# Second attention of a decoder: scores as three products of high and low parts

### Which function is being tuned?

```python
    x = x + _L0_attn_ref(_layernorm(x), ...)                 # first attention
    x = x + _L0_xattn_ref(ctx_1024, _layernorm(x), ...)      # cross attention
    x = x + _L0_ffn_ref(_layernorm(x), ...)                  # second attention, then experts
    ...
def _L0_ffn_ref(x, ...):                                     # B, S, D = 4, 256, 128
    xn = _ln(x, ln1_g, ln1_b)
    q, k, v = jnp.split(xn @ Wqkv + bqkv, 3, axis=-1)        # 16 heads of 8
    scores = jnp.einsum('bqhd,bkhd->bhqk', q, k) / jnp.sqrt(8.0)
    attn = jax.nn.softmax(scores, axis=-1)                   # over all 256 keys
    ctx = jnp.einsum('bhqk,bkhd->bqhd', attn, v).reshape(b, s, d)
    x = x + ctx @ Wo + bo
    ...
```

### Which lines change?

In the second attention alone, the keys and queries are split once into a float32r copy (high) and what the copy leaves (low). GpSimd places the high and the low part of each head's queries with two multiplications, and each score product becomes three float32r products that add up in PSUM: high with high, high with low, low with high. ScalarE writes the keys twice, VectorE makes one copy and two differences more for each half of the tokens. The new tiles share memory with tiles that are not in use at that time.

```diff
+        with ... nc.sbuf_tensor("k_high", [P, NT * P], f32r) as k_high, nc.sbuf_tensor("k_low", [P, NT * P], f32r) as k_low:
+        with ... nc.sbuf_tensor("qm_high", [P, HG, T], f32r) as qm_high, ...
+                nc.sbuf_tensor("q_high", [P, NT * P], f32r) as q_high, nc.sbuf_tensor("q_low", [P, NT * P], f32r) as q_low:
+        qm_low = z_high[:, :].rearrange("p (j t) -> p j t", j=HG)
...
-                self.causal, self.clip = causal, clip
+                self.causal, self.clip, self.split = causal, clip, not causal
+                self.k_split = sem(f"{tag}_k_split") if self.split else None
...
# TensorE, scores of one head
+                        if a.split:
+                            out, of, heads = bank[j][:, u * T:u * T + keys], bass.ds(b * T, keys), slice(u * P, (u + 1) * P)
+                            mm(out, qm_high[:, j, heads], k_high[:, of], start=True, stop=False)
+                            mm(out, qm_high[:, j, heads], k_low[:, of], start=False, stop=False)
+                            last = mm(out, qm_low[:, j, heads], k_high[:, of], start=False, stop=True)
+                            continue
...
# ScalarE, for each half of the tokens
-                    activation(kT[:, h * BANK:(h + 1) * BANK], bank[4 + h][:, :], ACT.Identity, bias=bias_k)\
-                        .then_inc(a.k_ready, 1)
+                    half = slice(h * BANK, (h + 1) * BANK)
+                    last = activation(kT[:, half], bank[4 + h][:, :], ACT.Identity, bias=bias_k)
+                    if a.split:
+                        activation(k_high[:, half], bank[4 + h][:, :], ACT.Identity, bias=bias_k).then_inc(a.k_split, 1)
+                    else:
+                        last.then_inc(a.k_ready, 1)
...
# VectorE, for each half of the tokens
-                    v.tensor_scalar(qT[:, h * BANK:(h + 1) * BANK], bank[2 + h][:, :], bias_q, scale_q,
-                                    ALU.add, ALU.mult).then_inc(a.qv_ready, 1)
+                    part = slice(h * BANK, (h + 1) * BANK)
+                    last = v.tensor_scalar(qT[:, part], bank[2 + h][:, :], bias_q, scale_q, ALU.add, ALU.mult)
+                    if a.split:
+                        link(last)
+                        link(v.tensor_copy(q_high[:, part], qT[:, part]))
+                        last = v.tensor_tensor(q_low[:, part], qT[:, part], q_high[:, part].bitcast(f32), ALU.subtract)
+                    last.then_inc(a.qv_ready, 1)
+                    if a.split:
+                        dve.wait_ge(a.k_split, h + 1)
+                        v.tensor_tensor(k_low[:, part], kT[:, part], k_high[:, part].bitcast(f32), ALU.subtract)\
+                            .then_inc(a.k_ready, 1)
                     aside(h)
...
# GpSimd, one head
-                        pool.tensor_tensor(qm[:, j, :], qT[:, bass.ds(b * T, T)],
-                                           headmask[:, bass.ds(g * HG + j, 1)].broadcast_to([P, T]), ALU.mult)\
-                            .then_inc(a.qm_ready, 1)
+                        alone = headmask[:, bass.ds(g * HG + j, 1)].broadcast_to([P, T])
+                        if a.split:
+                            pool.tensor_tensor(qm_high[:, j, :], q_high[:, bass.ds(b * T, T)].bitcast(f32), alone, ALU.mult)
+                            pool.tensor_tensor(qm_low[:, j, :], q_low[:, bass.ds(b * T, T)].bitcast(f32), alone, ALU.mult)\
+                                .then_inc(a.qm_ready, 1)
+                        else:
+                            pool.tensor_tensor(qm[:, j, :], qT[:, bass.ds(b * T, T)], alone, ALU.mult)\
+                                .then_inc(a.qm_ready, 1)
```

More of the change, by code:

```diff
@@ L130, in decoder @@
             pass
+        with nc.sbuf_tensor("before_split", [P, 2 * NC * P], f32), nc.sbuf_tensor("k_high", [P, NT * P], f32r) as k_high, \
+                nc.sbuf_tensor("k_low", [P, NT * P], f32r) as k_low:
+            pass
         kx = kvx[:, 0:NC * P]
@@ L168, in decoder @@
             pass
+        QM, LIMITED = 2 * NT * P + NT * D, 2 * NT * P + NT * D + HG * T + 2 * HG * ROWS + 2 * HG * T
+        with nc.sbuf_tensor("before_qm", [P, QM], f32), nc.sbuf_tensor("qm_high", [P, HG, T], f32r) as qm_high, \
+                nc.sbuf_tensor("before_q", [P, LIMITED - QM - HG * T], f32), \
+                nc.sbuf_tensor("q_high", [P, NT * P], f32r) as q_high, nc.sbuf_tensor("q_low", [P, NT * P], f32r) as q_low:
+            pass
+        qm_low = z_high[:, :].rearrange("p (j t) -> p j t", j=HG)
         arena = sb("arena", [P, ARENA])
@@ L188, in decoder @@
         v_tok = area(NT, D)
+        assert area.at == QM
         qm = area(HG, T)
@@ L191, in decoder @@
         prob = area(HG, 2, T)
+        assert area.at == LIMITED
         limited = area(HG, 2, T)
```

### What did one profiled run look like?

The page is one execution under the profiler, slowest core; times in us unless marked ns, Lnnn a source line. Parts: engine busy times, 40 slices in busy tenths (PEclk is TensorE's granted clock), DMA queues, the critical chain, the costliest instruction groups (busy, mean ns, idle before and its releaser), DMA issues.

```text
span 1001.0 us, 21520 instructions
## 1 busy us (share of the span) xinstructions
PE 908.6 (91%) x6712; PEld 744.0 (74%) x6712; DVE 618.3 (62%) x1689; ACT 527.6 (53%) x1526; POOL 240.6 (24%) x457
## 2 busy tenths in 40 slices
PE   5899979999999999999999799998978788778788
PEld 3677768888888888888888677776768466666565
DVE  4778766666666666655564478886523566666574
ACT  1577745555555555555554067774435376666241
POOL 3444220000000000000000333331154376776200
PEclk9899999999999999999999899999879799999896
DMA  7000000000000000000000300001211000000000
GB/s 272 1 1 0 0 1 1 2 1 2 0 0 0 0 0 0 0 0 0 0 0 0 108 1 1 0 0 24 90 38 36 22 2 0 0 0 0 22 1 22
DMA packets 9400, 16.15 MB, mean 16 GB/s; under 512 B 817, under 2 KB 5041, under 8 KB 8977
## 3 DMA queue, kind: packets, MB, share of 16 engines
q1 hardware_dynamic: 8400, 13.68, 4.1%
q0 software_dynamic: 960, 1.97, 0.9%
HBM read 13.61 MB, written 2.03 MB: 16 GB/s over the span
## 4 chain that ended last, share of the span: by engine, by line
PE 76%; DVE 8%; ACT 6%; issue 5%; POOL 2%; DMA 1%; DVEq 1%; another core or an unknown queue 1%; ACTq 0%; POOLq 0%; SPq 0%
PE psum L549 10%; PE psum L681 9%; PE psum L693 9%; PE psum L569 5%; PE psum L661 5%; PE psum L662 4%; PE psum L663 4%; PE psum L653 4%; PE psum L646 3%; PE psum L587 3%; PE psum L621 2%; PE psum L762 1%; ACT arena L1048 1%; PE psum L840 1%; DVE arena L1369 1%
## 5 line engine op out<-in xcount | busy, mean ns | idle before, releaser
L1486 DVE TENSOR_REDUCE xnegmax<-psum 128x1 f32<-128x768 f32 x128 | 122.3, 956 | 138.7 <-PE psum L663 138.5
L549 PE MATMUL psum<-arena 128*128 (+2 forms) x768 | 188.0, 360 | 0.9 <-ACT arena L1051 0.2
L1149 ACT ACTIVATE arena<-psum,xnegmax 128x768 f32<-128x768 f32 x128 | 115.6, 903 | 138.6 <-DVE xnegmax L1486 97.4
L1833 POOL TENSOR_TENSOR arena<-arena,pack_a 128x256 f32 (+1 forms) x192 | 117.5, 615 | 163.0 <-PE psum L549 63.4
L1051 ACT ACTIVATE arena<-psum,arena 128x256 f32<-128x256 f32 (+1 forms) x256 | 112.3, 445 | 61.6 <-DVE arena L1356 28.7
L569 PE MATMUL psum<-pack_a,arena 128*128 128x128 f32 x704 | 110.4, 278 | 30.2 <-ACT arena L1058 24.3
L549 PEld LDWEIGHTS psum<-arena 128*128 128x128 f32 x768 | 123.3, 194 | 9.2 <-issue 2.8
L569 PEld LDWEIGHTS psum<-pack_a,arena 128*128 128x128 f32 x704 | 79.8, 142 | 50.9 <-ACT arena L1058 25.2
L681 PE MATMUL psum<-pack_a,arena 128*128 128x128 f32 x768 | 106.8, 275 | 0.2 <-ACT arena L1140 0.2
L661 PE MATMUL psum<-kv_high,xq_high 128*128 128x384 f32 x256 | 101.3, 396 | 1.9 <-DVE kv_low L1481 1.6
L1879 POOL COPY acur<-A_all 128x128 f32 (+1 forms) x18 | 5.3, 295 | 387.2 <-PE psum L646 387.2
(11 more groups left out here) (284 smaller groups left out, 1630.7 us busy)
## 6 DMA issues: line engine op xcount, KB each, us to landing
w1all<-in_w SPq DMA_DIRECT2D x1, 2048.0 KB, 9.7
arena<-in_w SPq DMA_DIRECT2D x1, 2048.0 KB, 9.5
pack_v<-in_pack_v SPq DMA_DIRECT2D x1, 1088.0 KB, 9.4
pack_l<-in_pack_l SPq DMA_DIRECT2D x1, 1079.5 KB, 12.4
pack_q<-in_pack_q SPq DMA_DIRECT2D x1, 1024.0 KB, 7.2
pack_f<-in_pack_f SPq DMA_DIRECT2D x1, 684.0 KB, 10.6
pack_a<-in_pack_a SPq DMA_DIRECT2D x1, 649.0 KB, 6.8
pack_b<-in_pack_b SPq DMA_DIRECT2D x1, 578.0 KB, 9.9
```

The source lines that it names most:

```text
L549: last = mm(bank[j][:, u * T:u * T + keys], qm[:, j, u * P:(u + 1) * P], kT[:, bass.ds(b * T, keys)], start=True, stop=not a.causal)
L1149: activation(xprob[:, u % 2, half * KEYS:(half + 1) * KEYS].rearrange("p (c w) -> p c w", c=2), src, ACT.Exp, bias=xnegmax[:, u % 2, half: ...
L1486: v.tensor_reduce(xnegmax[:, u % 2, half:half + 1], banks_pair(half), AX.XY, ALU.max, negate=True)\
L1833: pool.tensor_tensor(qm[:, j, :], qT[:, bass.ds(b * T, T)], headmask[:, bass.ds(g * HG + j, 1)].broadcast_to([P, T]), ALU.mult)\
```

### How long did it take before?

| what | before |
|---|---|
| median of 3 runs | 1000.49 us (999.79 to 1001.84) |
| the profiled execution's own time, its span | 1002.86 us, 1001.0 us |
| TensorE busy, of the span | 908.6 us, 91% |
| VectorE, ScalarE, GpSimd busy | 618.3, 527.6, 240.6 us |
| second attention: first and last row maximum (L1358) start | 581.4 us, 681.9 us |
| one of its L1358, 128x512 elements | 681 ns |
| one GpSimd placing of a head's queries (L1833) | 614 ns |
| L549 matmul records in all three attentions | 768, 188.0 us |

### What did the forecast say?

TensorE was taken to set the second attention's pace. A gain of 9.6 us over 16 groups, less 1.5 for uneven load and 2.7 for the start, gave -5.4 us: 995.1 us, between 991.5 and 998.8.

### Did it help?

The kernel needs nearly the same time, 0.45% more.

| what | before | after |
|---|---|---|
| median, 27 runs each | 999.92 us (995.79 to 1003.69) | 1005.24 us (999.23 to 1008.56) |
| ratio after to before | | 1.0045, 95% interval 1.0033 to 1.0058: 4.5 us longer, 3.3 to 5.8 (the two medians lie 5.3 us apart) |
| profiled execution, its span | 1002.86, 1001.0 us | 1005.24, 1003.4 us |
| last statistics of the block's input to first row maximum | 15.32 us | 20.28 us |
| first to last row maximum of the second attention | 100.50 us | 98.39 us |

The lower four lines are differences of starts in the traces, the first three on VectorE, the last from the fourth head's transposes on TensorE to those of the next group. The first three add up to 125.5 and 128.5 us: in the trace the stage became 3.0 us longer.

A forecast was written before the change was run, and what follows sets the result against it.

The forecast's parts named there:

- two terms of my sum: Second attention: the loop's gain, 9.6 us less 1.5 given back, and the lengthening of the stage's start, 2.7 us.
- The price of a product: Second attention's scores on TensorE: a float32r product of 256 columns costs 0.115 to 0.12 us, six 0.69 to 0.73.
- The way to a slower end that I called the strongest: Score products: 0.173 us is a pitch, not columns; six cost 1.04 us, kernel 1014.7 us; chance of slower 0.09.
- an uneven load: Second attention's loop: VectorE runs at 87% of the new group with uneven load, so 1.5 us are given back.
- the loop gain I had forecast: Second attention's loop: 16 groups gain 9.6 us, of which 1.5 are given back, leaving 8.1.
- the 0.5 of my sum: Gain per group of four heads in the second attention: 0.6 us before the 1.5 us given back over the loop.
- its second placing stays off the path: GpSimd in the loop: two tiles per head, about 5 us a group, cost nothing, with a whole group of lead.
- the three added VectorE passes of the first half: Stage's start, first half: three more VectorE passes, the last behind ScalarE's second key pass, lengthen it by about 1.9 us.
- the copy and difference of the second: Stage's start, second half: VectorE's copy and difference stand before the scores and add 0.8 us.

### Why was the prediction wrong?

**The main cause.** I forecast 995.1 us and a gain of 5.4; the kernel lost 4.5 (3.3 to 5.8). A ring of waits through TensorE, VectorE and ScalarE held a group at 6.59 us, where it had taken 6.62 us before, though TensorE's work in it had fallen to 5.97 us. So two terms of my sum failed. The loop gained 2.1 us (from 100.50 to 98.39 us between the first and the last row maximum) where I had 8.1, and the stage's start grew by 5.0 us (15.32 to 20.28) where I had 2.7. Together with 0.15 us at the stage's end that is +3.0 us in the trace, against -5.4 forecast.

**The price of a product was right.** I read 0.115 to 0.12 us for 256 columns of float32r from products of 384 columns that start 0.173 us apart. It was 0.12 us, six took 0.71 us instead of the 0.86 of the float32 products, and the sum of TensorE's products fell to 5.97 us a group, as I had it. (Where nothing else held it a group took 6.20 us, in turns 6.0 and 6.4; what fills the rest is not shown.) The way to a slower end that I called the strongest, that the 0.173 us is a pitch which the columns do not set, fell: six products would have taken 1.04 us.

**The step that failed: from TensorE's work to the length of a group.** I compared the engines' busy times, found VectorE at 87% of the new group and gave back 1.5 us for an uneven load. The group was held by a ring of waits instead. The fourth head's transposes wait for ScalarE's copy of the second head's transposes; ScalarE makes that copy behind the exponentials of the next group's first two heads; these wait for VectorE's maxima; and VectorE takes the first of them behind the copy of the last fourth head's transposes and the end of a group. One turn took 6.59 us on average in the changed kernel, in none of which a score product stands. In the kernel before a group took 6.62 us, and the ring had about half a microsecond to spare in it: ScalarE's copy had ended 0.50 us before the transposes behind it began.

With ScalarE's copy put ahead of the second head's exponentials in the changed kernel, and nothing else touched, a group took 6.20 us, the loop (first to last row maximum) fell to 92.34 us, 8.16 less than before, and the kernel took 994.97 us (ratio to before 0.9960, 0.9933 to 0.9987). That is the loop gain I had forecast, but partly by luck: a group gained 0.42 us and not the 0.5 of my sum, and the loop's first and last groups gave the rest. The time is no support for my sum either: in that run's trace the stage was only 1.4 us shorter than before. The same exchange in the kernel before gave 0.9991 (0.9970 to 1.0012). And with the splitting kept and the old float32 product put back, the time stayed at 1005.35 us.

**GpSimd.** I said that its second placing stays off the path. TensorE never waited for it; but GpSimd's work reached the ring through VectorE. VectorE's rows of the loop, 592 to 672 us, before, then after, then with the splitting and both placings kept and the old product put back (line, operation, shapes, count, busy us, mean ns):

```profile
L1358 DVE TENSOR_REDUCE arena<-psum 128x2 f32<-128x512 f32 x48 | 31.9, 681 | 2.9 <-PE psum L549 2.6 <-issue 0.2
...
L1384 DVE COPY arena<-arena 128x256 f32<-128x256 f32 x12 | 6.2, 517 | 0.4
...
L1408 DVE COPY arena<-arena 128x64 f32 x12 | 2.6, 216 | 0.1
```

```profile
L1392 DVE TENSOR_REDUCE arena<-psum 128x2 f32<-128x512 f32 x48 | 31.8, 680 | 0.3
...
L1418 DVE COPY arena<-arena 128x256 f32<-128x256 f32 x13 | 7.8, 600 | 0.4
...
L1442 DVE COPY arena<-arena 128x64 f32 (+1 forms) x13 | 4.8, 370 | 0.0
```

```profile
L1440 DVE COPY arena<-arena 128x64 f32 (+1 forms) x12 | 2.3, 192 | 0.0
```

What reads PSUM kept its 680 ns; the two copies from SBUF to SBUF went from 517 to 600 and from 216 to 370 ns. It is not GpSimd's doubled load by itself: with that load and the old product the small copy took 192 ns. It is when a placing falls on it. Over eight groups in the middle of the changed kernel's trace the copy took 195 ns in every second one, in which GpSimd stood idle beside it, and 551 to 566 ns in the others, in which a placing ran beside it all the while:

```profile
638.48 0.61 POOL L1869 TENSOR_TENSOR qm_high<-q_high,pack_a 128x256 fp32r x1 [0.30 <-PE psum L568]
638.57 0.57 DVE L1442 COPY arena<-arena 128x64 f32 x1
```

TensorE's score products release the placings, so shorter products move them. VectorE's stretch of the ring, from its copy of the fourth head's transposes to the first maximum, was 1.74 us before, 1.74 with both placings and the old product, 2.06 with the new products and one placing, and 2.19 in the changed kernel. So most of the 0.45 us that the ring grew by comes with the new products, and 0.13 with the second placing; with one placing for each head and no splitting at all, three products kept, the loop took 96.94 us, 1.45 less. The Trainium skill (GPSIMD Engine Reference, Specifications) says that GpSimd shares its SBUF interfaces with VectorE and contends with those of its instructions that run in a 2-port mode or have two SBUF inputs; the rows agree in that copies from SBUF to SBUF grew and reads of PSUM did not, and no run shows the mode. No run moved a placing alone, so that the coincidence is the cause is read from the trace and not shown by an experiment.

**The start.** I priced the three added VectorE passes of the first half with 1.9 us and the copy and difference of the second with 0.8. The start grew by 5.0. Up to the second half's first product it grew by 2.7 us, 0.8 more than I had; from that half's third product to the first row maximum by 0.8 us, as I had it. What I left out is TensorE's clock, 1.5 us. Waiting for that longer VectorE chain, TensorE was idle for 2.77 us, the granted clock fell to its lower level (0.50 from 578 to 580 us, 1.00 there in the kernel before), the second half's first product took 2.08 us instead of 1.12, and from the first to the third product it took 3.29 us instead of 1.82. With the difference that makes the low part of the keys moved behind the normalisation and the values, the idle time was 0.61 us, the product took 1.12 us again and the start 16.32 us: 3.96 us came back, 2.1 of them ahead of the product, mostly VectorE's wait and pass, 1.5 by the clock and 0.4 behind it. The Trainium skill (TensorE: Matmul & The Clock Gate, What's actually happening) calls the slow clock the default that activity lifts; these two traces agree.

**What stays open.** The stage explains 3.0 us of the 4.5 (3.3 to 5.8). The rest is not explained. The code that both kernels share took 562.2 to 566.7 us ahead of this stage in the eight single traces (566.0 before, 563.8 after) and 303.5 to 311.2 us behind it (309.4 before, 311.1 after), so one trace of each can't settle so small a rest. In the trace after, TensorE ran at the half clock from 974 us to the end, in the trace before only in parts of it; but the kernel before with ScalarE's exchange showed the long half clock too, so the change is not shown to cause it. With the low part of the keys made later on VectorE the changed kernel took 997.39 us (ratio 0.9973, 0.9940 to 1.0006), 7.9 us under the changed kernel, of which the start explains 4.0. No run has this and ScalarE's exchange together. Two products without use in TensorE's idle gap brought the timed median to 998.97 us (ratio 0.9996, 0.9969 to 1.0023), but their profiled execution was the slowest of ten and had the same slow start, so why is open as well.

### What carries over to other kernels?

A row that is full to the last tenth hides every ring of waits that is just a little shorter than it. Before a saving on the busiest engine is multiplied by the number of rounds, follow one turn of the waits through the other engines in program order (who frees the buffer, behind what does that stand, what does that wait for) and take its length as the floor; the sum of busy times of an engine is not that floor. The length is not fixed either: a faster operation releases others at other times, and one of them that then falls on a neighbour's copy may lengthen the ring. Where the ring is the floor, moving one operation ahead of another may be worth more than a faster operation. And work that is put in once at a stage's start is paid in full where another engine waits for what stands behind it.

### What did the runs show of the hardware that I had not expected?

- A float32r product of 256 columns with fresh weights started every 0.12 us; two float32 products of the same size took 0.86 us, 0.43 each.
- TensorE's granted clock was 0.50 from 570 to 574 us in the changed kernel, 0.96 from 574 to 576 and 0.50 again from 578 to 580, behind 2.77 us of idleness: a product of 512 columns took 2.08 us for its two records. With 0.61 us of idleness it was 1.00 at that place, and the product took 1.12.
- VectorE's copy of 64 elements from SBUF to SBUF took 195 ns with GpSimd idle beside it and 551 to 566 ns with a placing of GpSimd beside it all the while, in eight groups of the same trace. Over the loop its mean went from 216 to 370 ns, but stayed at 192 ns with GpSimd's load doubled and the old product. The means of VectorE's reads of PSUM did not change by more than 1 ns.
- The same instructions behind the stage took 303.5 to 311.2 us from trace to trace. The granted clock at the end differs between them (0.70 from 970 us on in the trace before, 0.55 in that after), but does not account for all of it.
